# Delta attention, one head pair at a time: preparation work is moved from the recurrence into the levels, and the loop body is made longer

## The chip, the cores and the metric

The kernel runs on 1 core of one Trainium2 chip. The metric is the device time of one execution in microseconds (us). Before the change it is 6574.57 us, the median of 3 runs (6570.91 to 6575.32).

The engines are called PE (TensorE, matrix products), DVE (VectorE), ACT (ScalarE), POOL (GpSimd) and SP (the queue that issues most DMAs). "ps" is PSUM, eight banks that PE writes and that DVE and ACT read.

## The reference, cut to what matters

The program is a two-layer decoder over 4 sequences of 512 tokens. The change touches only the attention of the second layer, a gated delta rule with 16 heads of width 128:

```python
def _L1_attn_ref(hidden_states, Wq, Wk, Wv, conv_q_w, ..., Wfa, Wfb, dt_bias, Wb, Wga, Wgb, o_norm_w, Wo):
    q = short_conv(hidden_states @ Wq, conv_q_w)      # 4 taps in time, then silu
    k = short_conv(hidden_states @ Wk, conv_k_w)
    v = short_conv(hidden_states @ Wv, conv_v_w)
    g = (hidden_states @ Wfa @ Wfb).reshape(B, T, H, D)
    g = -jnp.exp(A_log) * jax.nn.softplus(g + dt_bias)
    beta = jax.nn.sigmoid(hidden_states @ Wb)
    q = l2norm(q) * D ** (-0.5);  k = l2norm(k)
    def step(S, inp):                                 # over 512 tokens
        qt, kt, vt, gt, bt = inp
        S = S * jnp.exp(gt)[..., :, None]
        u = (vt - einsum('bhk,bhkv->bhv', kt, S)) * bt[..., None]
        S = S + kt[..., None] * u[..., None, :]
        return S, einsum('bhk,bhkv->bhv', qt, S)
    go = (hidden_states @ Wga @ Wgb).reshape(B, T, H, D)
    o = rmsnorm(o, o_norm_w) * jax.nn.sigmoid(go)     # the out gate
    return o.reshape(B, T, H * D) @ Wo
```

## The kernel before, in words

**Units.** The attention is cut into 32 units. A unit is one head (of 16) and one half of the batch, that is two sequences (`NS = 2`, called streams s = 0 and 1), each cut into 4 chunks of 128 tokens (`TJ = 4`). While the main part of unit u is computed, the preparation of unit u+1 runs beside it. The queues of the engines are written out by hand: for each engine one loop over the units gives the order in which the pieces stand, and the engines meet only through semaphores that count up. Nothing reorders anything, so a piece that waits holds all that stands behind it on its engine.

**Preparation of a unit** (helpers with `prep` in the loops): `gates` (product for the decay), `gate_abs`, `gate_ln`, `gate_dec`, `gate_max`, `gate_sum` (softplus and exponential of it), six `project` pieces in the order k, k, q, q, v, v (one for each stream), each followed by `convolve` on DVE and `silu` on ACT. For k and q ACT also squares the result (`nsq`, `qsq`). `k_squares` on PE sums the squares of k over the channels, `k_norm` on ACT turns the sums into an inverse root by Ln and Exp, and `keys` on POOL multiplies k by it. `q_squares` and `q_sums` do the sums for q. `out_gate` on PE and `tanh` on ACT give the gate of the output. `diagonal` multiplies q and k of the same token, `v_turned` and `v_beta` turn v and scale it by beta.

**Main part of a unit**: seven levels, block widths 1, 2, 4 up to 64 (`LEVELS`), which build the inverse of a triangular matrix by doubling. In a level l, PE makes a product Y, turns T, makes the `pairs` of the next level and updates; ACT copies Y and the turned T (`N_`) out of PSUM; DVE masks and updates; POOL scales keys and queries by the decay (`scale`), and the pairs of level l+1 wait for the scaling of level l. Then the recurrence, `recur(u, 0)` to `recur(u, 3)`, one for each chunk, in which PE, DVE and ACT alternate in a chain through the state S: product with S, W on DVE, product for U, U copied by ACT, product for the new S, S on DVE. Last, `project_out` with `add_out` on DVE.

**Loop.** One call of `emit` writes one block with a queue for each engine. Before: one unit of preparation alone, a hardware loop of 7 rounds with 4 units each (`SUB = 4`), and a last block of 4 units of which 3 prepare. At the start of every block all semaphores are cleared and all engines meet at a barrier (`Signals.fresh`, its branch is L54).

**Shared places.** The small products of the preparation use two PSUM banks in turn: `misc(u, m)` is bank 6 or 7 by the parity of 11u + m, and the slots m are numbered in the order of use. A product into a slot must wait until the one before it in the same bank has been read. So, before, `out_gate` waits for the DVE reader of the gates (`p_max`), `q_squares` for `tanh` (`p_th`), `k_squares` for `tanh` and `q_sums`, and `diagonal` for the Ln of `k_norm` (`p_ln`).

Of the kernel before, what the change touches and what calls it, by code (L numbers as in the profile page):

```python
# [21 lines left out]
B, L, D = 4, 512, 512  # L22
# [855 lines left out]
def delta_attention(nc, C, W):  # L878
# [12 lines left out]
    with ExitStack() as ctx:  # L891
# [79 lines left out]
        NS, NCU, TU, SUB = 2, TJ * 2, 2 * L, 4  # L971
# [18 lines left out]
        gm, kn = nsq, qsq  # L990
# [11 lines left out]
        GT, OG, QS, KS, DG, VT, MISC = 0, 2, 4, 5, 7, 9, 11  # L1002
# [22 lines left out]
        def emit(h0, nmain, nprep, k0):  # L1025
# [19 lines left out]
            with nc.Block() as blk:  # L1045
# [35 lines left out]
                def _(pe):  # L1081
# [21 lines left out]
                    def out_gate(u):  # L1103
                        for s in range(NS):
                            pe.wait_ge(S["p_max"], NS * u + s + 1)
# [12 lines left out]
                    def k_squares(u):  # L1118
                        for s in range(NS):
                            pe.wait_ge(S["p_ksq"], NS * u + s + 1)  # L1120
                            if s == 0:
                                pe.wait_ge(S["p_th"], NS * u + NS)
                            else:
                                pe.wait_ge(S["p_qc"], u + 1)
# [3 lines left out]
                    def diagonal(u, s):  # L1128
                        pe.wait_ge(S["p_ln"], NS * u + s + 1)
# [152 lines left out]
                    for u in range(steps):  # L1282
# [5 lines left out]
                        if main:  # L1288
                            y0(u)
                            pairs(u, 1, LEVELS[1])  # L1290
                        if prep:
                            project(u, 0)
                        for l in range(1, LAST + 1):
                            if main:
                                level(u, l, LEVELS[l])
                            if prep and l < LAST:
                                project(u, l)
                        if prep:
                            out_gate(u)
                        if main:  # L1300
                            recur(u, 0)
                        if prep:
                            q_squares(u)
                        if main:
                            recur(u, 1)
                        if prep:
                            k_squares(u)
# [3 lines left out]
                        if prep:  # L1311
                            diagonal(u, 0)
                        if main:
                            turn(u, TJ - 1)
# [8 lines left out]
                def _(act):  # L1323
# [37 lines left out]
                    def k_norm(u):  # L1361
                        act.wait_ge(S["p_qs"], u + 1)
# [59 lines left out]
                    for u in range(steps):  # L1422
# [12 lines left out]
                        for l in range(3, LAST + 1):  # L1435
                            if main:
                                level(u, l, LEVELS[l])
                            if prep:
                                silu(u, l - 2)
                        if main:  # L1440
                            recur(u, 0)
                        if prep:
                            tanh(u)
                        if main:
                            recur(u, 1)
                        if prep:
                            silu(u, 5)
                        if main:
                            recur(u, 2)
# [1421 lines left out]
```

## Time and profile before

| | us |
|---|---|
| median of 3 runs | 6574.57 |
| profiled execution, its own time | 6568.53 |
| span of that execution on the core | 6566.7 |
| first unit starts in PE's main loops | 2140.56 |
| first products of the unit without preparation | 5116.18 |
| mean granted clock of TensorE over the span | 0.905 |

Busy time is 84% of the span on PE, 43% on DVE, 34% on ACT and 30% on POOL. The ends of matmuls are modelled and can cover a short wait, so PE's time is read here from starts of groups and from the idle times that the timeline names. "Granted clock" is the share of full speed at which TensorE was clocked; it takes two values, 1.00 (2.4 GHz) and 0.50 (1.2 GHz). An fp32 product stands in the trace as two matmuls, so the 4 products of one `project` piece are counted as x8.

### The profile page before, as it was taken

Reading aid. Unit: us, or ns where it says so; the run is one execution under the profiler, and the core shown is the slowest. Engines: PE = TensorE matmul, PEld = TensorE weight load, DVE = VectorE, ACT = ScalarE, POOL = GpSimd, SP = SyncE. Lnnn points to the kernel's source line nnn. Section 1 sums busy time; section 2 is a strip of 40 time slices with the busy share of each in tenths; the row PEclk is TensorE's granted clock in tenths of the full one; section 3 lists DMA queues with packets and bytes.
Section 4 is the critical chain, followed back from the end, with each engine's and each line's share of the span. In section 5 each row is a group of like instructions: output and inputs, shape, how many; then the busy total and the mean of one; then the engine's idle time right before and its main releaser. Section 6 shows DMA issues by size and latency. Waiting matters only on the chain. (4 is left out here: it accounts for less than half of the span.)

```text
span 6566.7 us, 101276 instructions
## 1 busy us (share of the span) xinstructions
PE 5487.7 (84%) x37850; PEld 3543.6 (54%) x37850; DVE 2835.7 (43%) x5984; ACT 2261.1 (34%) x5200; POOL 1984.5 (30%) x2881
## 2 busy tenths in 40 slices
PE   5788758886676888888888888888889799979998
PEld 3454444443333666656655665665566455557675
DVE  3354431112232555555555555555555466642112
ACT  3344431112113444444444344343434255531110
POOL 1132110000000554454455445445444443302001
PEclk9888879998787989989999899999999899979999
DMA  3000020000100000000000000000000100005554
GB/s 81 0 0 0 0 78 0 0 0 11 42 4 13 15 15 15 12 10 15 10 15 15 15 12 10 15 10 15 15 15 6 46 5 1 1 18 176 178 171 139
DMA packets 150744, 196.88 MB, mean 30 GB/s; under 512 B 36368, under 2 KB 104720, under 8 KB 150288
## 3 DMA queue, kind: packets, MB, share of 16 engines
q1 hardware_dynamic: 116048, 143.59, 7.0%
q10 hardware_dynamic: 29136, 30.54, 1.4%
q0 software_dynamic: 5120, 16.78, 0.8%
q8 instruction: 287, 4.70, 0.3%
q14 instruction: 153, 1.25, 0.1%
HBM read 154.06 MB, written 36.83 MB: 29 GB/s over the span
## 5 line engine op out<-in xcount | busy, mean ns | idle before, releaser
L1635 POOL TENSOR_TENSOR d_KQ<-d_KQ,d_dec 128x256 f32<-128x256 f32 x896 | 601.2, 692 | 686.5 <-PE ps L1169 640.7
L1099 PE MATMUL ps<-d_xT,d_wqkv 128*128 128x512 f32 x1536 | 747.1, 632 | 0.8 <-DVEq L1483 0.8
L1099 PEld LDWEIGHTS ps<-d_xT,d_wqkv 128*128 128x128 f32 x1536 | 290.0, 199 | 316.4 <-issue 300.9
L1481 DVE SCALAR_TENSOR_TENSOR d_conv<-ps,d_cw,d_conv 128x509 f32<-128x509 f32 (+2 forms) x576 | 431.2, 749 | 66.7 <-issue 37.6
L1169 PE MATMUL ps<-d_KQ,d_kS 128*64 128x64 f32 x6656 | 301.6, 233 | 162.0 <-POOLq L1638 93.2
L1506 DVE TENSOR_TENSOR d_M<-ps,d_maskf 128x256 f32<-128x256 f32 x448 | 189.8, 424 | 535.8 <-PE ps L1169 531.8
L1169 PEld LDWEIGHTS ps<-d_KQ,d_kS 128*64 128x64 f32 x6656 | 267.6, 145 | 208.2 <-POOLq L1638 103.8
L1670 POOL MEMSET d_M<- 128x1024 f32 x1 | 1.0, 951 | 1193.9 <-POOLq L54 1193.9
L2472 PE MATMUL ps<-e_xs,e_w 128*112 128x256 f32 x1472 | 321.5, 379 | 0.0
L1387 ACT ACTIVATE d_Y<-ps,d_rowm 128x256 f32<-128x256 f32 x256 | 119.8, 480 | 577.6 <-PE ps L1191 577.6
L608 PE MATMUL ps<-g_xT,g_w 128*128 128x512 f32 x704 | 307.7, 600 | 4.1 <-PEq L113 4.1
L1636 POOL TENSOR_TENSOR d_kS<-d_kS,d_dec 128x256 f32<-128x256 f32 x448 | 304.3, 679 | 0.0
L2472 PEld LDWEIGHTS ps<-e_xs,e_w 128*112 128x112 f32 x1472 | 260.5, 177 | 66.8 <-issue 11.3
L366 PE MATMUL ps<-ga_qb,ga_kS 128*128 128x256 f32 x896 | 230.1, 414 | 36.0 <-ACTq L436 35.0
L1279 PE MATMUL ps<-d_wo,d_kS 128*128 128x512 f32 x512 | 237.9, 608 | 13.4 <-DVE x L1580 11.8
L1269 PE MATMUL ps<-d_Ur,d_A 128*128 128x128 f32 x512 | 129.2, 343 | 138.0 <-ACT d_Ur L1411 138.0
L1654 POOL TENSOR_TENSOR d_kS<-d_kS,d_qsq 128x512 f32<-128x512 f32 x64 | 81.1, 1268 | 505.9 <-ACT d_qsq L1369 500.2
L1508 DVE COPY_PREDICATED d_A<-d_masku,ps 128x256 f32<-128x256 uint32 x448 | 231.0, 516 | 0.0
L608 PEld LDWEIGHTS ps<-g_xT,g_w 128*128 128x128 f32 x704 | 135.2, 193 | 174.7 <-issue 174.7
L2552 ACT ACTIVATE e_sl<-ps 112x256 f32<-112x256 f32 x124 | 47.6, 384 | 527.2 <-PE ps L2472 527.2
L366 PEld LDWEIGHTS ps<-ga_qb,ga_kS 128*128 128x128 f32 x896 | 177.9, 206 | 85.6 <-ACTq L436 60.9
L2486 PE MATMUL ps<-e_w,e_hT 112*128 112x512 f32 x496 | 217.8, 592 | 0.0
(426 smaller groups left out, 11252.4 us busy)
## 6 DMA issues: line engine op xcount, KB each, us to landing
e_w<-in_L_ffn_w SPq DMA_DIRECT2D x46, 896.0 KB, 7.8
e_w<-in_L_ffn_w ACTq DMA_DIRECT2D x23, 896.0 KB, 6.8
d_bdec<-scratch SPq DMA_DIRECT2D x32, 512.0 KB, 3.6
e_xr<-rows_in SPq DMA_DIRECT2D x23, 512.0 KB, 3.9
rows_out<-e_rows SPq DMA_DIRECT2D x23, 512.0 KB, 6.3
rows_in<-zero SPq DMA_DIRECT2D x2, 4096.0 KB, 13.8
g_w<-in_L_attn_W SPq DMA_DIRECT2D x2, 2816.0 KB, 19.3
x<-in_x SPq DMA_DIRECT2D x4, 1024.0 KB, 8.8
```

The lines of the kernel that those rows point to most:

```text
L366: mm = pe.matmul(ps[:, pair_bank(u, l, c // 2), a:a + 256], kS[:, u, P * c:P * c + P], qb[:, u, c, :, :].rearrange("p i t -> p (i t)"), st ...
L608: mm = pe.matmul(ps[:, 2 * (m % 2) + n, :], w[:, k, P * m:P * m + P], xT[:, k, :], start=(k == 0), stop=(k == KD - 1))
L1099: mm = pe.matmul(ps[:, 4 + J % 2, :], wqkv[:, n, k, :], xT[:, k, t:t + L], start=(k == 0), stop=(k == KD - 1))
L1169: mm = pe.matmul(bank[r, :, r.start // 2:r.stop // 2], kS[:, q, cc + r.start:cc + r.stop], t2, start=True, stop=True)
L1279: pe.matmul(ps[:, n % 4, :], kS[:, q, tokens(n)], wo[:, :], start=True, stop=True).then_inc(S["r_y"], 1)
L1481: dve.scalar_tensor_tensor(out[:, 3 - t:L], src[:, 0:L - 3 + t], cw[:, n, bass.ds(head(u), 1), t], out[:, 3 - t:L], ALU.mult, ALU.add)
L1506: dve.tensor_tensor(second(M_[:, cs, :], w), packed(bank[:, :, 0, :], w), packed(maskf[:, l, :].unsqueeze(1).broadcast_to((P, TJ, 64)), w) ...
L1508: dve.copy_predicated(second(A_[:, u % 2, cs, :], w), packed(masku[:, l, :].unsqueeze(1).broadcast_to((P, TJ, 64)), w), packed(bank[:, :, ...
L1635: pool.tensor_tensor(kq2[:, i], kq2[:, i], D1.broadcast_to((P, nblk, w)), ALU.mult)
L1636: pool.tensor_tensor(kf, kf, D2.broadcast_to((P, nblk, w)), ALU.mult)
L2472: mm = pe.matmul(ps[0:FP, 2 * (c % 2) + q, 0:TS], wt[:, k, FP * m:FP * m + FP], rhs, start=(k == 0), stop=(k == KD - 1))
L2486: mm = pe.matmul(ps[:, 4 + j, :], hT[:, n % 2, m, P * j:P * j + P], w2[w][:, m, :], start=(m == 0), stop=(m == FM - 1))
```

## The change: what it does, and the diff

Three things change, all in the one function.

1. Order. On PE the first two `project` pieces come as a unit begins, one before `pairs` of level 1 and one before level 1, and the other four follow levels 1 to 4 (before, one stood ahead of level 1 and five followed levels 1 to 5). `k_squares` stands behind level 3, `out_gate` behind level 5, and `q_squares` ahead of the recurrence. On ACT `k_norm` stands between levels 4 and 5, and `silu` and `tanh` all stand ahead of the recurrence. On DVE the convolutions move one place forward with the projections, and `q_sums` ahead of the recurrence. On POOL `keys` is split: the multiplication by the norm stands behind the scaling of level 5, the rest (`beta_keys`) behind level 6. `diagonal` of stream 0 stands between `recur` 1 and 2 on PE and DVE.
2. Slots and waits. The PSUM slots are renumbered in the new order, and with them three waits change. The norm of k no longer shares a tile with the squares of q (`gm = kn = nsq`).
3. Loop. `SUB` is 8: a hardware loop of 3 rounds with 8 units, and a last block of 8 units of which 7 prepare.

```diff
-        NS, NCU, TU, SUB = 2, TJ * 2, 2 * L, 4
+        NS, NCU, TU, SUB = 2, TJ * 2, 2 * L, 8
-        gm, kn = nsq, qsq
+        gm = kn = nsq
-        GT, OG, QS, KS, DG, VT, MISC = 0, 2, 4, 5, 7, 9, 11
+        GT, KS, OG, QS, DG, VT, MISC = 0, 2, 4, 6, 7, 9, 11
...
                     def out_gate(u):
-                            pe.wait_ge(S["p_max"], NS * u + s + 1)
+                            pe.wait_ge(S["p_ln"], NS * u + s + 1)
...
                     def k_squares(u):
-                            if s == 0:
-                                pe.wait_ge(S["p_th"], NS * u + NS)
-                            else:
-                                pe.wait_ge(S["p_qc"], u + 1)
+                            pe.wait_ge(S["p_max"], NS * u + s + 1)
...
                     def diagonal(u, s):
-                        pe.wait_ge(S["p_ln"], NS * u + s + 1)
+                        if s == 0:
+                            pe.wait_ge(S["p_th"], NS * u + NS)
+                        else:
+                            pe.wait_ge(S["p_qc"], u + 1)
```

PE's loop over the units:

```diff
                         if main:
                             y0(u)
+                        if prep:
+                            project(u, 0)
+                        if main:
                             pairs(u, 1, LEVELS[1])
                         if prep:
-                            project(u, 0)
+                            project(u, 1)
                         for l in range(1, LAST + 1):
                             if main:
                                 level(u, l, LEVELS[l])
-                            if prep and l < LAST:
-                                project(u, l)
-                        if prep:
-                            out_gate(u)
-                        if main:
-                            recur(u, 0)
+                            if prep and l <= 4:
+                                project(u, l + 1)
+                            if prep and l == 3:
+                                k_squares(u)
+                            if prep and l == 5:
+                                out_gate(u)
                         if prep:
                             q_squares(u)
                         if main:
+                            recur(u, 0)
                             recur(u, 1)
                         if prep:
-                            k_squares(u)
+                            diagonal(u, 0)
```

On ACT:

```diff
                     def k_norm(u):
-                        act.wait_ge(S["p_qs"], u + 1)
...
                             gate_dec(u)
                             silu(u, 0)
-                        for l in range(3, LAST + 1):
-                            if main:
-                                level(u, l, LEVELS[l])
-                            if prep:
-                                silu(u, l - 2)
+                            silu(u, 1)
```

On POOL, and the loop over the blocks:

```diff
+                            if prep and l == 5:
+                                keys(u)
                         if prep:
+                            beta_keys(u)
                             half_tanh(u)
-                            keys(u)
...
-        with nc.Fori(0, H // 2 - 1) as i:
-            emit(2 * i, SUB, SUB, 1)
-        emit(H - 2, SUB, SUB - 1, 1)
+        with nc.Fori(0, 2 * H // SUB - 1) as i:
+            emit(SUB // 2 * i, SUB, SUB, 1)
+        emit(H - SUB // 2, SUB, SUB - 1, 1)
```

PE, start of a unit, before. L1143 is `v_turned` of the unit before, L1169 are the pairs of levels 0 and 1, L1089 `gates`, L1179 the turned mask, L1099 a projection, L1191 the Y product of level 1:

```order
L1143 MATMUL ps<-ident,d_vb 128x128 x8
L1169 MATMUL ps<-d_KQ,d_kS 64x2x32 x16
L1089 MATMUL ps<-d_f1T,d_wfg 128x512 x2
L1179 MATMUL ps<-ident,d_M 128x128 x8
L1169 MATMUL ps<-d_KQ,d_kS 64x2x32 x16
L1099 MATMUL ps<-d_xT,d_wqkv 128x512 x4
L1191 MATMUL ps<-d_T,d_M 64x64 x16
```

The same stretch in the changed kernel:

```order
L1143 MATMUL ps<-ident,d_vb 128x128 x8
L1169 MATMUL ps<-d_KQ,d_kS 64x2x32 x16
L1089 MATMUL ps<-d_f1T,d_wfg 128x512 x2
L1179 MATMUL ps<-ident,d_M 128x128 x8
L1099 MATMUL ps<-d_xT,d_wqkv 128x512 x4
L1169 MATMUL ps<-d_KQ,d_kS 64x2x32 x16
L1099 MATMUL ps<-d_xT,d_wqkv 128x512 x4
L1191 MATMUL ps<-d_T,d_M 64x64 x16
```

One projection now stands between the two sets of pairs, and a second behind them.

PE, from the last projection of a unit to the second chunk of the recurrence, before. L1196 to L1230 are level 6 (L1211 turns the keys), L1107 is `out_gate`, L1256 to L1269 chunk 0 of the recurrence, L1114 `q_squares`:

```order
L1099 MATMUL ps<-d_xT,d_wqkv 128x512 x4
L1196 MATMUL ps<-d_T,d_M 64x64 x8
L1202 MATMUL ps<-ident,d_T 128x128 x8
L1211 MATMUL ps<-ident,d_kS 128x128 x8
L1230 MATMUL ps<-d_N,d_Y 64x64 x8
L1107 MATMUL ps<-d_g1T,d_wfg 128x512 x2
L1256 MATMUL ps<-d_vb,d_N 128x128 x2
L1267 MATMUL ps<-d_Ur,d_M 128x128
L1269 MATMUL ps<-d_Ur,d_A 128x128
L1267 MATMUL ps<-d_Ur,d_M 128x128
L1269 MATMUL ps<-d_Ur,d_A 128x128
L1114 MATMUL ps<-ones,d_qsq 128x2 x8
```

The same stretch in the changed kernel:

```order
L1227 MATMUL ps<-d_Y,d_N 32x32 x16
L1107 MATMUL ps<-d_g1T,d_wfg 128x512 x2
L1196 MATMUL ps<-d_T,d_M 64x64 x8
L1202 MATMUL ps<-ident,d_T 128x128 x8
L1211 MATMUL ps<-ident,d_kS 128x128 x8
L1230 MATMUL ps<-d_N,d_Y 64x64 x8
L1114 MATMUL ps<-ones,d_qsq 128x2 x8
L1256 MATMUL ps<-d_vb,d_N 128x128 x2
L1267 MATMUL ps<-d_Ur,d_M 128x128
L1269 MATMUL ps<-d_Ur,d_A 128x128
L1267 MATMUL ps<-d_Ur,d_M 128x128
L1269 MATMUL ps<-d_Ur,d_A 128x128
```

Between levels 5 and 6 the out gate stands where a projection stood, and `q_squares` has moved ahead of chunk 0.

ACT, levels 4 to 6, before. L1387 and L1392 copy Y of levels 4, 5 and 6, L1398 copies the turned T, L1348 is silu, L1353 the square of q:

```order
L1387 ACTIVATE d_Y<-ps,d_rowm 128x16x16 x2
L1398 COPY d_N<-ps 128x32x8 x2
L1348 ACTIVATE d_KQ<-d_conv 128x512
L1353 ACTIVATE d_qsq<-d_KQ 128x512
L1392 COPY d_Y<-ps 32x4x32 x4
L1398 COPY d_N<-ps 128x16x16 x2
L1348 ACTIVATE d_KQ<-d_conv 128x512
L1353 ACTIVATE d_qsq<-d_KQ 128x512
L1392 COPY d_Y<-ps 64x4x64 x2
```

The same stretch in the changed kernel, where silu is L1349, the square of q L1354, and L1365 and L1369 are the Ln and the Exp of `k_norm`:

```order
L1387 ACTIVATE d_Y<-ps,d_rowm 128x16x16 x2
L1398 COPY d_N<-ps 128x32x8 x2
L1365 ACT_TABLE_LOAD
L1365 ACTIVATE d_nsq<-ps,eps 128x512 x2
L1369 ACT_TABLE_LOAD
L1369 ACTIVATE d_nsq<-d_nsq 128x512 x2
L1392 COPY d_Y<-ps 32x4x32 x4
L1398 COPY d_N<-ps 128x16x16 x2
L1349 ACT_TABLE_LOAD
L1349 ACTIVATE d_KQ<-d_conv 128x512
L1354 ACTIVATE d_qsq<-d_KQ 128x512
L1349 ACTIVATE d_vb<-d_conv 128x512
```

`k_norm` with its two table loads now stands ahead of the Y copy of level 5, and a third load brings silu back. A unit has seven table loads instead of five; the seventh stands ahead of the Exp of `gate_abs`.

## Rows read from the trace of the kernel before

**Rows 1.** First line of the page: busy time, share of the span, instructions.

```profile
PE 5487.7 (84%) x37850; PEld 3543.6 (54%) x37850; DVE 2835.7 (43%) x5984; ACT 2261.1 (34%) x5200; POOL 1984.5 (30%) x2881
```

**Rows 2.** Windows: stretch, its length, busy of each engine, PEclk, DMA share, GB/s.

```profile
2140.56:5116.18 2975.62, 2611.87 (x25048) 1811.48 (x25048) 1613.67 (x3286) 1227.90 (x2908) 1438.42 (x2108) 0.92 0.04 13
2428.30:2531.40 103.10, 85.71 (x810) 59.83 (x808) 52.42 (x108) 40.50 (x98) 46.75 (x69) 0.90 0.01 4
2531.40:2623.30 91.90, 82.83 (x810) 57.24 (x808) 52.03 (x106) 38.85 (x92) 46.06 (x69) 0.93 0.08 23
2623.30:2717.50 94.20, 82.56 (x813) 56.33 (x809) 52.08 (x107) 39.72 (x96) 46.42 (x69) 0.95 0.03 9
```

**Rows 3.** Timeline of PE, a unit's start: start, length, instruction, count, idle before.

```profile
2622.22 1.16 PE L1169 MATMUL ps<-d_KQ,d_kS 128*64 128x64 f32 x32
2623.31 2.04 PE L1089 MATMUL ps<-d_f1T,d_wfg 128*128 128x512 f32 x4
2630.17 1.00 PE L1169 MATMUL ps<-d_KQ,d_kS 128*64 128x64 f32 x16 [2.90 <-POOLq L1638]
2631.10 5.01 PE L1099 MATMUL ps<-d_xT,d_wqkv 128*128 128x512 f32 x8
2636.04 1.15 PE L1191 MATMUL ps<-d_T,d_M 64*64 64x64 f32 x32
```

**Rows 4.** Timeline of PE, levels 4 to 6 of that unit.

```profile
2659.09 1.15 PE L1191 MATMUL ps<-d_T,d_M 64*64 64x64 f32 x32
2667.17 0.69 PE L1196 MATMUL ps<-d_T,d_M 32*32 32x32 f32 x32
2675.48 1.14 PE L1196 MATMUL ps<-d_T,d_M 64*64 64x64 f32 x16
```

**Rows 5.** Timeline of PE, from that unit's out gate to its output projection.

```profile
2679.83 1.98 PE L1107 MATMUL ps<-d_g1T,d_wfg 128*128 128x512 f32 x4
2685.17 1.95 PE L1114 MATMUL ps<-ones,d_qsq 128*128 128x2 f32 x16 [1.62 <-ACT d_sg L1358]
2702.57 0.79 PE L1269 MATMUL ps<-d_Ur,d_A 128*128 128x128 f32 x2 [4.45 <-ACT d_Ur L1411]
2704.01 1.75 PE L1134 MATMUL ps<-d_KQ,d_kS 128*128 128x128 f32 x8
2711.87 3.70 PE L1279 MATMUL ps<-d_wo,d_kS 128*128 128x512 f32 x8 [1.11 <-DVE x L1580]
```

**Rows 6.** Timeline of ACT, that unit: copies of level 4, then k_norm.

```profile
2660.86 0.81 ACT L1398 COPY d_N<-ps 128x256 f32<-128x256 f32 x2
2697.30 1.28 ACT L1365 ACT_TABLE_LOAD   x1
2701.22 1.15 ACT L1369 ACTIVATE d_qsq<-d_qsq 128x512 f32<-128x512 f32 x2
```

**Rows 7.** Timeline of PE, the last unit: recurrence without any preparation in it.

```profile
5158.70 0.93 PE L1256 MATMUL ps<-d_vb,d_N 128*128 128x128 f32 x4
5160.53 0.81 PE L1245 MATMUL ps<-d_St,d_KQ 128*128 128x128 f32 x4
5163.48 0.87 PE L1245 MATMUL ps<-d_St,d_KQ 128*128 128x128 f32 x4
5169.15 0.77 PE L1237 MATMUL ps<-ident,d_Y 128*128 128x128 f32 x2
5170.37 7.13 PE L1279 MATMUL ps<-d_wo,d_kS 128*128 128x512 f32 x16 [0.45 <-DVE d_kS L1546]
```

**Rows 8.** Windows, columns as in rows 2.

```profile
2688.40:2691.80 3.40, 3.40 (x15) 3.02 (x14) 0.86 (x3) 1.19 (x5) 0.00 (x0) 0.50 0.00 0
2203.70:2210.50 6.80, 6.80 (x33) 6.80 (x34) 1.53 (x6) 0.80 (x3) 1.04 (x1) 0.50 0.28 84
5135.70:5177.50 41.80, 38.55 (x502) 30.18 (x501) 20.88 (x56) 15.04 (x53) 19.24 (x35) 1.00 0.01 2
```

**Rows 9.** Waits in the attention: engine, line waited for, us in total, times, longest.

```profile
PE ps L1169 <- PEq L54: 44.8, 8, 6.7
```

More of the change, by code:

```diff
@@ L1310, in _ @@
                             recur(u, 3)
-                        if prep:
-                            diagonal(u, 0)
-                        if main:
                             turn(u, TJ - 1)
@@ L1434, in _ @@
                             silu(u, 0)
-                        for l in range(3, LAST + 1):
-                            if main:
-                                level(u, l, LEVELS[l])
-                            if prep:
-                                silu(u, l - 2)
+                            silu(u, 1)
                         if main:
-                            recur(u, 0)
+                            level(u, 3, LEVELS[3])
                         if prep:
-                            tanh(u)
+                            silu(u, 2)
                         if main:
[L1445 to L1449, printed above, removed]
+                            level(u, 4, LEVELS[4])
                         if prep:
@@ L1452, in _ @@
                         if main:
-                            recur(u, 3)
+                            level(u, 5, LEVELS[5])
+                        if prep:
+                            silu(u, 3)
+                            silu(u, 4)
+                        if main:
+                            level(u, 6, LEVELS[6])
+                        if prep:
+                            silu(u, 5)
+                            tanh(u)
+                        if main:
+                            for c in range(TJ):
+                                recur(u, c)
                         if prep:
@@ L1592, in _ @@
                             mask(u, 1, LEVELS[1])
+                        if prep:
+                            convolve(u, 0)
                         for l in range(1, LAST + 1):
@@ L1598, in _ @@
                                 update(u, l, LEVELS[l])
-                            if prep:
-                                convolve(u, l - 1)
+                            if prep and l < LAST:
+                                convolve(u, l)
                                 if l == 1:
                                     gate_sum(u)
-                        if main:
-                            recur(u, 0)
                         if prep:
@@ L1607, in _ @@
                         if main:
-                            for c in range(1, TJ):
-                                recur(u, c)
+                            recur(u, 0)
+                            recur(u, 1)
                         if prep:
@@ L1612, in _ @@
                         if main:
+                            recur(u, 2)
+                            recur(u, 3)
                             gate(u, TJ - 1)
@@ L1655, in keys, with beta_keys @@
                             pool.drain().then_inc(S["p_kn"], 1)
+                    def beta_keys(u):
                         for s in range(NS):
```

## The prediction, made before the changed kernel was run

> **What bounds the kernel now.** I read the page first: PE is busy for 84% of the span, all others for under half [rows 1]. That sum hides short waits, so the windows come next. From the first pairs of the first unit to the first pairs of the last one there are 31 units in 2975.62 us, 96.0 us each with the block starts, at a granted clock of 0.92 [rows 2]. A unit inside a block takes 94.2 us, the one that ends a block 103.1, the one that begins a block 91.9 [rows 2]. Last comes PE's timeline of one unit, which has three places where the matrix engine stands still.
>
> As a unit begins, PE has the second half of the pairs of level 1 to issue and waits 2.90 us for POOL's scaling of level 0; a wait of 0.4 us stands before the first half. The clock is then down, and one projection takes 5.01 us where it takes 3.6 at full clock [rows 3]. In the levels PE does not wait: levels 4 and 5 take 8.1 us each with their projection (2659.09 to 2667.17, 2667.17 to 2675.48 with 0.4 of wait), of which 3.6 is the projection [rows 4]. In the tail, `q_squares` waits 1.62 us for ACT's tanh, then chunk 3 of the recurrence waits 4.45 us for the copy of U, which on ACT stands behind `k_norm`; and the output projection waits 1.11 us for DVE [rows 5]. So a unit is bound by PE's own order of work, with some 10 us of waits in it, and not by any engine's sum.
>
> **The clock.** It falls after the first two waits of the tail and after the one at the start: 3.4 us at 0.50 in the unit shown, 6.8 us in others [rows 8]. The three falls cost what the sum below adds and removes.
>
> **The part at the start.** Before: pairs of level 0 at 2622.22, level 1 at 2636.04, 13.8 us with one projection in it [rows 3]. After: a projection stands between the two sets of pairs, so the 3.6 us of it cover the 0.4 + 2.9 us of POOL's scaling (the pairs would be ready at 2630.2, and PE now comes to them at about 2629.9). With no idle there, the clock has no reason to fall, which gives back 0.5 x 3.4 = 1.7. So 13.8 - 3.3 - 1.7 = 8.8, plus the second projection 3.6: 12.4 us.
>
> **The levels.** Level 1 with a projection is 8.1 less the turning of T, 1.2: 6.9. Levels 2, 3 and 4 stay at 8.1. Level 3 gets `k_squares`, 4 products of the width of the out gate, 1.8 us (that piece starts at 2679.83 and has length 1.98, of which the last 0.2 overlaps) [rows 5]. Level 5 loses its projection (8.3 - 3.6 = 4.7) and gets the out gate, 1.8. Level 6 is 2675.48 to 2679.83, 4.35 [rows 4, 5]. One new wait: ACT now does both silus of k ahead of the Y copy of level 3 (1.4 us more in front of it, against 0.9 us of slack), and the turned T of level 3 comes 0.5 us late. Sum with the start: 12.4 + 6.9 + 3 x 8.1 + 1.8 + 0.5 + 4.7 + 1.8 + 4.35 = 56.8.
>
> What `k_norm` costs here: its two table loads, Ln and Exp take from 2697.30 to 2701.22 + 1.15, 5.1 us [rows 6]. ACT has ended the copies of level 4 at 2661.67, PE's Y of level 5 starts at 2667.17, and ACT's copy 0.5 later [rows 4, 6]: 6 us of room for 5.1. I take it as hidden by PE's pairs of level 5, update and projection, with 0.9 us to spare. If that cover is gone, every us of it is paid 31 times. The multiplication by the norm on POOL (2.7 us) then stands ahead of the scaling of level 6, which is needed only for the turned keys, three groups later: hidden, at most 1 us if not. DVE has 6.2 to 7.5 us of work in an 8.1 us level: hidden. `silu` of q and v (3.3 us with the third load) has 5 us between levels 5 and 6.
>
> The Trainium skill, page "ScalarE: Activation LUTs", section "What ACT_TABLE_LOAD costs", puts a switch of table at 1.283 us of load plus about 1.38 us of drain. The trace does not agree: the Ln row of this case follows its load directly, since load, Ln, load and Exp fit into 5.1 us [rows 6]. By the page `k_norm` would take 7.8, 1.8 us more than its room, and the total 56 us more than mine.
>
> **The tail.** Last unit: the recurrence without anything in it takes 1.83 us from its first product to the next chunk, 2.95 for chunk 1, and from 5163.48 to the last turn at 5169.15 5.7 for chunks 2 and 3 [rows 7]. Added: `q_squares` 1.8 [rows 5], and ahead of it a wait for tanh, which now stands behind the last copies of level 6, silu and drain: about 1.0 us (1.6 now, bounds 0 and 2.5). `diagonal` of stream 0 between chunks 1 and 2: 1.7 [rows 5], and 0.3 for DVE, which does its part ahead of W. After the last product: the turn 0.75, `diagonal` 1.7, the output projection 7.1 [rows 7] without the 1.11 of wait (POOL's power comes at once, because `keys` is no longer ahead of it), `v_turned` 1.0. Sum: 1.0 + 1.8 + 1.8 + 2.95 + 1.7 + 0.3 + 5.7 + 0.75 + 1.7 + 7.1 + 1.0 = 25.8. The whole unit at full clock is 82.6 us.
>
> **Clock in the tail.** The wait for tanh and `q_squares`, whose products have two columns, stay together and are followed by a recurrence. Before, the clock falls there in each unit. I keep one fall: where it lasts 3.4 us it stretches one chunk by 1.2 us; where it lasts 6.8 it also doubles `q_squares`, 2.9. Of the 31 falls there 19 are of the longer kind, mean 2.2. The second fall followed the 4.45 us wait, and goes with it. Unit: 82.6 + 2.2 = 84.8, taken as 84.9.
>
> The Trainium skill, page "TensorE: Matmul & The Clock Gate", section "Part 1: The HAM clock gate (the "warmup" mystery)", says that the reduced rate is the default and only activity lifts it. That speaks against this change, which takes `out_gate` and `k_squares` out of a thinly used recurrence. The trace has the case: in the last unit, with nothing between its chunks, the clock is 1.00 for 41.8 us [rows 8].
>
> **The loop.** Seven of the block starts lie within the 31 units, three after. One costs (103.1 + 91.9) - 2 x 94.2 = 6.6 us; PE stands 6.7 us each time [rows 2, 9]. After the change it hides no wait at the unit's start any more, so 7.5 each. More code in a block I take as free: nothing in PE's timeline waits for code, and the trace of before can't show it for the longer block; bounds 0 and 3 us a unit on the three starts alone, under 10.
>
> The preparation alone, ahead of the first block, no longer ends with the 5.1 us of `k_norm`: between 0 and 5.1 gained, 3 taken. Of the last unit nothing changes.
>
> **Sum.** 31 x 84.9 + 3 x 7.5 = 2654.4 against 2975.6: 321 less, with 3 of the preparation 324. The profiled execution took 6568.5, so 6244.5; the median of the runs lies 6 above it: 6250 us, 4.9% faster.
>
> **Rivals.**
> - ACT is late in the levels. For it: a unit has two table loads more (2.6 us), `k_norm` has under 1 us to spare, and the level 3 copy is late already. Against it: ACT is idle for over half of the time. Price 4 us a unit: 31 x 4 = 124, so 6374.
> - The clock does not fall at all. For it: in the last unit it stays up, and the wait is shorter. Against it: the low part with `q_squares` is there before too, and the clock fell each time. 31 x 2.3 = 71 less: 6179.
> - The recurrence waits behind `q_squares`. Before, chunk 0 was ahead of it; now the chain last convolution, silu, tanh, `q_squares` stands in front of everything. If the last convolution ends late on DVE, that wait is 4 us instead of 1: 31 x 3 = 93, so 6343.
> - Slower: the clock stays at its lower level from the wait for tanh to the end of the output projection. PE-bound groups there (1.8 + 3.4 + 7.1 + 1.0 = 13.3) double, and four chunks take 1.2 more each: 18 us, unit 100.6, 31 x 100.6 + 22.5 - 2975.6 = +165, 6740. It decides from 11 us lost to the clock per unit. Against it: the row at 1.00. The rule of the Trainium skill's page "TensorE: Matmul & The Clock Gate" cited above would give this case.
> - The moves do nothing and only the four block starts count: 27 less, 6547.
>
> **Chances.** My forecast 0.62 (its own range 6195 to 6305), ACT late 0.14, clock up 0.10, the wait at `q_squares` 0.08, slower 0.04, loop alone 0.02. The likeliest is 6250. The range goes from the clock case to the two delays, 6180 to 6355, and leaves out part of ACT's case and the last two. A change within 0.2%, 13 us, can't be told from none here; half of the loop's case, with dearer block starts, lies there. Faster 0.95, same 0.01, slower 0.04.
>
> **What would show it.** Right: units of 84 to 86 us between the first products of two units, no wait before the pairs of level 1, none in chunk 3, ACT's Exp of `k_norm` ending before Y of level 5, one fall of the clock per unit, before or in chunk 1. Wrong: a PE wait for `d_Y` or `d_N` at levels 3 to 6, a wait of over 2 us before `q_squares`, a second fall of the clock, or block starts of over 10 us.

## The result, and the profile after

The changed kernel takes 6134.7 us, the median of 4 runs (6129.24 to 6140.07), against 6574.94 before (4 runs). The ratio is 0.9331, with a 95% interval of 0.9314 to 0.9347: 440 us less, where 324 were forecast. The time lies below the stated range. The profiled execution took 6129.24 us, 439.3 less than the one before; forecast for it were 6244.5, so 115 us are to be explained.

First line of the page of the changed kernel, columns as in [rows 1]:

```profile
PE 5326.1 (87%) x37850; PEld 3423.5 (56%) x37850; DVE 2843.8 (46%) x5984; ACT 2348.2 (38%) x5264; POOL 1989.6 (32%) x2881
```

As many matmuls as before take 162 us less of busy time. That is not less work: TensorE ran less of the time at 1.2 GHz (the windows below).

Windows of the changed kernel, columns as in [rows 2]: the 31 units, then a unit with a fall of the clock, one without, one that ends a block and one that begins one.

```profile
2136.32:4675.64 2539.32, 2453.15 (x25049) 1695.13 (x25049) 1621.05 (x3286) 1312.73 (x2970) 1443.20 (x2108) 0.97 0.05 15
2301.70:2384.00 82.30, 80.12 (x812) 55.66 (x808) 52.21 (x107) 42.35 (x98) 46.52 (x69) 0.96 0.07 20
2384.00:2463.70 79.70, 77.38 (x813) 52.74 (x809) 52.27 (x107) 42.47 (x98) 46.63 (x69) 1.00 0.03 10
2707.50:2797.20 89.70, 80.80 (x810) 56.36 (x808) 52.66 (x108) 43.26 (x100) 46.89 (x69) 0.93 0.02 5
2797.20:2878.40 81.20, 78.89 (x810) 54.45 (x808) 51.87 (x106) 41.56 (x94) 46.25 (x69) 0.97 0.09 26
```

Against [rows 2] the 31 units take 436.3 us less, 14.1 us each, and the granted clock has gone from 0.92 to 0.97. A unit without a fall takes 79.7 us. A mean unit, block starts left out, takes 81.2 us. The block start shown costs (89.7 + 81.2) less two mean units, 8.5 us; the three starts within the 31 units cost 7.3 us on average.

The timeline of PE in the unit that has no fall, columns as in [rows 3] ("..." stands for rows left out). It answers to [rows 3], [rows 4] and [rows 5]:

```profile
2384.03 2.04 PE L1089 MATMUL ps<-d_f1T,d_wfg 128*128 128x512 f32 x4
2386.78 3.60 PE L1099 MATMUL ps<-d_xT,d_wqkv 128*128 128x512 f32 x8
2390.31 1.30 PE L1169 MATMUL ps<-d_KQ,d_kS 128*64 128x64 f32 x32
2395.17 1.15 PE L1191 MATMUL ps<-d_T,d_M 64*64 64x64 f32 x32
...
2410.13 1.15 PE L1191 MATMUL ps<-d_T,d_M 64*64 64x64 f32 x32
...
2418.12 1.88 PE L1122 MATMUL ps<-d_nsq,ones 128*128 128x512 f32 x4
2419.93 1.15 PE L1191 MATMUL ps<-d_T,d_M 64*64 64x64 f32 x32
...
2428.01 0.69 PE L1196 MATMUL ps<-d_T,d_M 32*32 32x32 f32 x32
...
2434.60 1.14 PE L1196 MATMUL ps<-d_T,d_M 64*64 64x64 f32 x16
...
2439.90 1.95 PE L1114 MATMUL ps<-ones,d_qsq 128*128 128x2 f32 x16 [0.88 <-ACT d_sg L1359]
2441.71 0.69 PE L1256 MATMUL ps<-d_vb,d_N 128*128 128x128 f32 x4
...
2443.53 0.81 PE L1245 MATMUL ps<-d_St,d_KQ 128*128 128x128 f32 x4
...
2446.48 1.06 PE L1134 MATMUL ps<-d_KQ,d_kS 128*128 128x128 f32 x8
2447.37 0.61 PE L1245 MATMUL ps<-d_St,d_KQ 128*128 128x128 f32 x4
...
2448.51 0.71 PE L1256 MATMUL ps<-d_Wr,d_N 128*128 128x128 f32 x4 [0.31 <-DVE d_Wr L1559]
...
2453.22 0.78 PE L1237 MATMUL ps<-ident,d_Y 128*128 128x128 f32 x2
2453.83 1.06 PE L1134 MATMUL ps<-d_KQ,d_kS 128*128 128x128 f32 x8
2454.74 7.03 PE L1279 MATMUL ps<-d_wo,d_kS 128*128 128x512 f32 x16
```

The pairs of level 1 (2390.31) come in one piece, without a wait. In this unit three of PE's waits are left, 0.88 us for tanh, 0.39 for the turned T of level 5 and 0.31 for W. The reader should look at 2446.48 and 2447.37: `diagonal` of one stream, 8 matmuls, keeps PE for 0.89 us. In [rows 5] the same 8 show a length of 1.75, under the lower clock; from start to start they kept PE for 1.59 us there.

ACT in another unit of the changed kernel: the copies of level 3, and what stands between levels 4 and 5:

```profile
2490.76 0.82 ACT L1387 ACTIVATE d_Y<-ps,d_rowm 128x256 f32<-128x256 f32 x2
2491.54 0.81 ACT L1398 COPY d_N<-ps 128x256 f32<-128x256 f32 x2
...
2501.33 0.81 ACT L1398 COPY d_N<-ps 128x256 f32<-128x256 f32 x2
2502.16 1.28 ACT L1365 ACT_TABLE_LOAD   x1
2503.45 1.27 ACT L1365 ACTIVATE d_nsq<-ps,eps 128x512 f32<-128x512 f32 x2
2504.79 1.28 ACT L1369 ACT_TABLE_LOAD   x1
2506.09 1.15 ACT L1369 ACTIVATE d_nsq<-d_nsq 128x512 f32<-128x512 f32 x2
2508.13 1.08 ACT L1392 COPY d_Y<-ps 32x128 f32<-32x128 f32 x4 [0.89 <-PE ps L1196]
```

`k_norm` ends at 2507.24 and ACT then waits 0.89 us for PE, as forecast (0.9).

### The profile page after: what moved, and what is told of

It is laid out like the page before. It is cut to its first block and busy times, and to the rows that moved or that the text cites. A ratio compares the mean times of both kernels' runs of the same rounds, so it can differ in the third digit from the quotient of the medians.

```text
span 6127.4 us, 101046 instructions
## 1 busy us (share of the span) xinstructions
PE 5326.1 (87%) x37850; PEld 3423.5 (56%) x37850; DVE 2843.8 (46%) x5984; ACT 2348.2 (38%) x5264; POOL 1989.6 (32%) x2881
## 5 line engine op out<-in xcount | busy, mean ns | idle before, releaser
L1099 PE MATMUL ps<-d_xT,d_wqkv 128*128 128x512 f32 x1536 | 706.5, 603 | 0.8 <-DVEq L1486 0.8
L1099 PEld LDWEIGHTS ps<-d_xT,d_wqkv 128*128 128x128 f32 x1536 | 276.5, 190 | 291.0 <-issue 277.5
L1169 PE MATMUL ps<-d_KQ,d_kS 128*64 128x64 f32 x6656 | 295.2, 231 | 47.2 <-PEq L54 18.4
L1169 PEld LDWEIGHTS ps<-d_KQ,d_kS 128*64 128x64 f32 x6656 | 263.8, 143 | 107.4 <-issue 94.9
L1387 ACT ACTIVATE d_Y<-ps,d_rowm 128x256 f32<-128x256 f32 x256 | 115.8, 476 | 540.9 <-PE ps L1191 540.8
L608 PEld LDWEIGHTS ps<-g_xT,g_w 128*128 128x128 f32 x704 | 135.1, 192 | 174.5 <-issue 174.5
L1279 PE MATMUL ps<-d_wo,d_kS 128*128 128x512 f32 x512 | 225.1, 592 | 0.4 <-DVE d_kS L1549 0.4
L504 POOL TENSOR_TENSOR ga_qS<-ga_qS,ga_dec 128x512 f32<-128x512 f32 x16 | 20.3, 1269 | 626.1 <-ACT ga_dec L424 624.2
L2771 POOL DMA_INDIRECT e_xn<-rows_out,e_posu x32 | 32.3, 1011 | 563.6 <-DMA rows_out<-e_rows 534.0
```

The source lines that it names most:

```text
L608: mm = pe.matmul(ps[:, 2 * (m % 2) + n, :], w[:, k, P * m:P * m + P], xT[:, k, :], start=(k == 0), stop=(k == KD - 1))
L1099: mm = pe.matmul(ps[:, 4 + J % 2, :], wqkv[:, n, k, :], xT[:, k, t:t + L], start=(k == 0), stop=(k == KD - 1))
L1169: mm = pe.matmul(bank[r, :, r.start // 2:r.stop // 2], kS[:, q, cc + r.start:cc + r.stop], t2, start=True, stop=True)
L1279: pe.matmul(ps[:, n % 4, :], kS[:, q, tokens(n)], wo[:, :], start=True, stop=True).then_inc(S["r_y"], 1)
```

## The experiments

Each line of the table is the median of its runs, the ratio to the kernel before with its interval, and, from the trace of one execution, the time of the 31 units with the mean granted clock in it. "Low" is the time in that stretch at 1.2 GHz, added up over the trace; a fall of 3.4 us over the first products of the first unit, which most of these kernels have, is not counted. The experiments ran in three rounds, each with its own runs of the kernel before (medians 6579.34 for e1 to e4, 6571.05 for e5 to e8, 6572.24 for e9, e10 and e12), and the ratios are to those. Where the intervals of two rows overlap, the difference of their medians is not told from nothing by the runs.

| | median us | ratio | 31 units us | clock | low us |
|---|---|---|---|---|---|
| before | 6574.94 | 1 | 2975.6 | 0.92 | 495 |
| changed kernel | 6134.70 | 0.9331 [0.9314, 0.9347] | 2539.3 | 0.97 | 150 |
| e1 loop of 8 alone | 6563.11 | 0.9975 [0.9963, 0.9986] | 2967.5 | 0.92 | 492 |
| e2 new order alone | 6159.67 | 0.9353 [0.9338, 0.9369] | 2577.3 | 0.96 | 188 |
| e3 before, one projection early | 6517.38 | 0.9899 [0.9882, 0.9915] | 2926.5 | 0.93 | 410 |
| e4 changed, start undone | 6298.00 | 0.9566 [0.9550, 0.9582] | 2713.8 | 0.94 | 324 |
| e5 changed, ACT work put back | 6335.90 | 0.9640 [0.9624, 0.9656] | 2742.9 | 0.94 | 324 |
| e6 as e5, PE kept busy | 6271.06 | 0.9541 [0.9525, 0.9557] | 2682.3 | 0.97 | 137 |
| e7 sums of q behind chunk 0 | 6092.01 | 0.9265 [0.9250, 0.9281] | 2501.1 | 0.99 | 68 |
| e8 diagonal at the end | 6146.48 | 0.9350 [0.9334, 0.9365] | 2556.4 | 0.96 | 212 |
| e9 blocks of 16 | 6125.05 | 0.9320 [0.9301, 0.9339] | 2524.3 | 0.97 | 137 |
| e12 e7 and e9 together | 6083.22 | 0.9252 [0.9233, 0.9272] | 2487.5 | 0.99 | 58 |
| e10 norm of k doubled in the levels | 6359.86 | 0.9676 [0.9660, 0.9692] | 2758.1 | 0.93 | 376 |

**The loop and the order apart (e1, e2).** e1 is the kernel before with

```diff
-        NS, NCU, TU, SUB = 2, TJ * 2, 2 * L, 4
+        NS, NCU, TU, SUB = 2, TJ * 2, 2 * L, 8
-        with nc.Fori(0, H // 2 - 1) as i:
-            emit(2 * i, SUB, SUB, 1)
-        emit(H - 2, SUB, SUB - 1, 1)
+        with nc.Fori(0, 2 * H // SUB - 1) as i:
+            emit(SUB // 2 * i, SUB, SUB, 1)
+        emit(H - SUB // 2, SUB, SUB - 1, 1)
```

> The kernel before with nothing changed but the loop: 3 rounds of 8 units instead of 7 of 4. Theory (a block start costs what the trace of before shows, 6.6 to 8.4 us): four fewer starts, 27 to 33 us less, about 6545. Rival (the gain beyond my forecast, 115 us, comes from the longer loop, by starts or code that cost far more than PE's 6.7 us of idle): 140 us less or more, under 6440.

Measured: 6563.11 us, 16 less than before (interval 9 to 24). So a block start was worth 4 us, less than forecast. PE's waits in e1 show why:

```profile
PE ps L1169 <- POOLq L1638: 100.4, 61, 2.9
PE ps L1169 <- PEq L54: 18.4, 4, 6.8
```

The same two in the kernel before are 93.2 us in 58 waits for POOL, and the 44.8 us of [rows 9]:

```profile
PE ps L1169 <- POOLq L1638: 93.2, 58, 2.9
```

PE stands 26.4 us less at the barriers and 7.2 us more for POOL (and 2.8 more for DVE at the output projection): a unit that follows a barrier has less of the other waits. The rival, a loop worth 140 us, falls.

e2 is the changed kernel with `SUB` back at 4.

> The changed kernel with the loop of before (7 rounds of 4 units): the new order alone. Theory: 4 block starts of 8 us more than the changed kernel, about 6168, so that the order makes over 90% of the gain. Rival (longer loop makes the surplus): 6270 or more.

Measured: 6159.67 us, 25 more than the changed kernel by the medians. By the ratios, each to its own round, it is 0.0022, some 14 us, and the intervals overlap. The new order makes the gain, 6.5% of the 6.7%. A block start is worth 4 to 6 us here. In the 31 units PE stands 41.2 us at barriers in e2 and 16.1 in the changed kernel, which fits the 6; that a start costs more in the new order than in the old one is not shown.

**The start of a unit (e3, e4).** e3 moves one piece in the kernel before, e4 undoes that piece in the changed one:

```diff
                         if main:
                             y0(u)
+                        if prep:
+                            project(u, 0)
+                        if main:
                             pairs(u, 1, LEVELS[1])
-                        if prep:
-                            project(u, 0)
```

and e4:

```diff
                         if main:
                             y0(u)
-                        if prep:
-                            project(u, 0)
-                        if main:
                             pairs(u, 1, LEVELS[1])
                         if prep:
+                            project(u, 0)
                             project(u, 1)
```

> The kernel before with one piece moved: the first projection stands ahead of the pairs of level 1 on PE. Theory (a wait of PE costs itself and the fall of the clock behind it): 3.3 us of wait and 1.7 us of clock in each of 31 units, 155 us less, 6420, and the total time at the lower clock in the attention falls by about a third. Rival (the clock falls somewhere else instead, only the wait is won): 102 us less, 6473. Rival (the wait comes back at the pairs of level 2): under 50 us less.

> The changed kernel with that one piece undone: pairs of level 1 first, then both projections. Theory (wait and clock): 31 x 5.0 = 155 us more than the changed kernel, 6290, a fall of the clock per unit at its start. Rival (wait alone): 102 more, 6237. If the two projections behind the pairs let POOL run ahead later on, less than 100.

Measured: e3 6517.38 us, a gain of 62 us, none of the three forecasts exactly and nearest to the last. PE's timeline of e3, where L1191 is the Y product of level 1 and L1169 behind it are the pairs of level 2:

```profile
2617.29 3.60 PE L1099 MATMUL ps<-d_xT,d_wqkv 128*128 128x512 f32 x8
2620.82 1.30 PE L1169 MATMUL ps<-d_KQ,d_kS 128*64 128x64 f32 x32
2622.66 0.68 PE L1191 MATMUL ps<-d_T,d_M 64*64 64x64 f32 x16 [0.54 <-DVE d_A L1509]
2623.55 0.68 PE L1191 MATMUL ps<-d_T,d_M 64*64 64x64 f32 x16 [0.20 <-DVE d_A L1509]
2624.21 0.69 PE L1169 MATMUL ps<-d_KQ,d_kS 128*64 128x64 f32 x16
2626.87 0.69 PE L1169 MATMUL ps<-d_KQ,d_kS 128*64 128x64 f32 x16 [1.98 <-POOLq L1639]
```

The wait of 2.90 us has gone, and 1.98 us of it come back one level later, with 0.7 us for DVE's mask. Added up over the attention, in e3:

```profile
PE ps L1169 <- POOLq L1639: 66.0, 34, 2.9
PE ps L1191 <- DVE d_A L1509: 24.3, 62, 0.7
```

Together these are 90.3 us, against 93.2 before. So the wait was split in pieces and hardly shortened, and most of the gain must be the clock: the low time falls from 495 to 410 us, a sixth where a third was forecast, and the falls that begin in the 15 us behind `gates` go from 22 to 6. One projection covers POOL once. In the changed kernel, which has a second one behind the pairs, PE does not wait for POOL in the 31 units at all; so both projections at the start are needed, as far as these two orders show.

e4 took 6298.00 us, 163 more than the changed kernel (155 forecast). PE's waits for POOL in it, over the whole attention (us in all, times, the longest):

```profile
PE ps L1169 <- POOLq L1641: 102.2, 61, 2.9
```

Of these, 97.6 us lie in the 31 units, 3.1 a unit. The 31 units take 174.5 us more than in the changed kernel in the profiled execution, which was 7 us above the median. So 65 us by the medians and 77 in the trace, 2.1 to 2.5 a unit, go beyond the wait; with them the low time rises from 150 to 324 us, and 27 falls begin at a unit's start where the changed kernel has none.

**The wait in the recurrence, and the clock by itself (e5, e6).** e5 puts ACT work of the size of `k_norm` back where it stood:

```diff
                             for c in range(TJ):
                                 recur(u, c)
+                                if prep and c == 2:
+                                    idle_norm(u)
...
+                    def idle_norm(u):
+                        act.wait_ge(S["p_qs"], u + 1)
+                        for s in range(NS):
+                            act.activation(qsq[:, own(s)], qsq[:, own(s)], ACT.Ln, bias=C.eps6[:, 0:1])
+                        act.drain()
+                        for s in range(NS):
+                            act.activation(qsq[:, own(s)], qsq[:, own(s)], ACT.Exp, scale=-0.5)
```

e6 adds products on PE in chunk 3, ahead of the product with S:

```diff
+                        if fill and c == TJ - 1:
+                            pe.wait_ge(S["p_qc"], u + 1)
+                            for n in range(4):
+                                pe.matmul(misc(u, DG + 1), C.ones[:, :], xT[:, n, 0:L], start=True, stop=True)
```

> The changed kernel with work of the size of the norm of k put back on ACT where it stood before, between chunks 2 and 3 of the recurrence: Ln and Exp with their table loads on the squares of q, which nobody reads any more then (5.0 us, result unchanged). Theory (a wait of PE costs itself and a fall of the clock): PE waits 4.4 us for the copy of U and the clock falls once more in each unit, together 6.0 to 6.5 us a unit, about 195 more than the changed kernel, 6330. Rival (the wait alone): 4.4 x 31 = 138 more, 6272.

> The same as e5, and PE makes four products 512 columns wide (3.6 us, written to a PSUM bank that is free then, and overwritten) while it would wait for the copy of U. The length of the chain through ACT is the same, only PE is not idle in it. Theory (it is PE's idleness that lets the clock fall): the second fall goes, and the run lies 1.6 to 2 us a unit, 50 to 60 us, below e5, about 6275. Rival (the clock part is not from this wait, or a fall costs nothing there): the same time as e5 within 15 us, or more by what the added products push back.

Measured: e5 6335.90 us, 201 more than the changed kernel; e6 6271.06, 136 more. The two kernels' waits for the copy of U, in the order e5, e6 (us in all, times, the longest):

```profile
PE ps L1269 <- ACT d_Ur L1419: 139.7, 31, 4.5
```

```profile
PE ps L1273 <- ACT d_Ur L1423: 34.5, 31, 1.1
```

And one unit of each at chunk 3 (in e6 the added products are L1262):

```profile
2562.63 0.43 PE L1264 MATMUL ps<-d_St,d_KQ 128*128 128x128 f32 x2
2567.56 0.80 PE L1269 MATMUL ps<-d_Ur,d_A 128*128 128x128 f32 x2 [4.50 <-ACT d_Ur L1419]
```

```profile
2550.45 3.60 PE L1262 MATMUL ps<-d_xT,ones 128*128 128x512 f32 x8
2553.88 0.38 PE L1268 MATMUL ps<-d_St,d_KQ 128*128 128x128 f32 x2
2555.38 0.49 PE L1273 MATMUL ps<-d_Ur,d_A 128*128 128x128 f32 x2 [1.11 <-ACT d_Ur L1423]
```

The length of the chain through ACT is nearly the same in both: from the product before to the product that needs U (2562.63 to 2567.56, 4.93 us; 2550.45 to 2555.38, 4.93 us). But e6 is 65 us faster although PE has 3.6 us more to do in each unit. The last products of e5 have length 0.80 where those of e6 have 0.49. What is left of e6 over the changed kernel, 136 us, is the 4.4 us of the forecast's wait alone (138). The windows of the 31 units, e5 and e6:

```profile
2140.21:4883.08 2742.87, 2516.01 (x25049) 1740.41 (x25049) 1626.11 (x3286) 1426.68 (x3128) 1442.73 (x2108) 0.94 0.05 14
```

```profile
2136.38:4818.64 2682.26, 2562.38 (x25297) 1737.84 (x25297) 1619.74 (x3286) 1426.78 (x3128) 1442.80 (x2108) 0.97 0.05 14
```

So a wait of PE of 4.5 us costs 6.6, and the 2.1 above it are the clock. That is shown by itself: idle PE, not the late copy, makes it. The low time is 324 us in e5 and 137 in e6. The Trainium skill's rule that activity lifts the reduced rate (page "TensorE: Matmul & The Clock Gate", section "Part 1: The HAM clock gate (the "warmup" mystery)") agrees with this pair.

**The rest of the clock (e7, e8).** e7 moves `q_squares` on PE, and `q_sums` on DVE, behind `recur(u, 0)`:

```diff
-                        if prep:
-                            q_squares(u)
                         if main:
                             recur(u, 0)
+                        if prep:
+                            q_squares(u)
+                        if main:
                             recur(u, 1)
```

e8 moves `diagonal(u, 0)` on PE and DVE from between `recur` 1 and 2 to behind `recur(u, 3)`.

> The changed kernel with the sums of q moved back behind chunk 0 of the recurrence, on PE and DVE; tanh stays ahead of the recurrence on ACT. Theory (PE's order decides, and chunk 0 can cover the 0.9 us wait for tanh and the sums the wait for the state): 0.9 to 1.4 us a unit less, 28 to 43 us, about 6100. Rival (as before the change, the products of two columns between idle stretches let the clock fall in each unit): 0 to 20 us more.

> The changed kernel with the product of q and k of stream 0 moved from between chunks 1 and 2 to behind chunk 3, as before the change. Theory (it fills PE's 0.3 to 0.5 us wait for the last turn, and DVE's part no longer delays W by 0.3): 0.6 us a unit less, 19 us, about 6115. Rival (POOL multiplies the queries of stream 0 ahead of the power that the output's addition waits for, so the output projection waits): 0.5 to 1 us a unit more, 6150 to 6165.

Measured: e7 6092.01 us, 43 less than the changed kernel. PE then waits 0.5 us for U in chunk 0 instead of 0.88 for tanh (15.7 us in all against 27.3), a unit without a fall takes 79.4 us, and the time at the lower clock falls from 150 to 68 us: most of what is won is clock. The rival expected falls in each unit; there are 16 in 31. PE's wait for U in e7, and the window of its 31 units:

```profile
PE ps L1267 <- ACT d_Ur L1412: 15.7, 31, 0.5
```

```profile
2142.36:4643.44 2501.08, 2426.02 (x25049) 1659.75 (x25049) 1618.67 (x3286) 1306.75 (x2970) 1443.08 (x2108) 0.99 0.05 15
```

e8 took 6146.48 us, 12 more, where 19 less were forecast; the intervals of the ratios overlap, so the 12 us are not told from nothing, but the 19 less did not come. Its fastest unit is as short as in the changed kernel (79.4 us), and PE's wait for W (9.7 us in the 31 units) is gone. The rival's wait at the output projection is there, but small: 5.9 us in all. What neither forecast named is the clock: the time at the lower clock is 212 us in this trace against 150. It looks as if the product between chunks 1 and 2 was worth more as filling than it cost as work; that rests on one trace of each kernel. The 31 units of e8, with the clock at 0.96:

```profile
2140.05:4696.46 2556.41, 2479.55 (x25048) 1723.57 (x25048) 1619.02 (x3286) 1314.76 (x2970) 1444.25 (x2108) 0.96 0.05 15
```

**Longer blocks, and the best order (e9, e12).** Only `SUB` changes, to 16; e12 has e7's order as well.

> The changed kernel with blocks of 16 units. Theory (a block start costs the 4 to 6 us that e1 and e2 measured, and longer code costs nothing): one block start within the 31 units instead of three, 8 to 13 us less, about 6124. Rival (the code of a longer block has to be fetched and is waited for): more than the changed kernel, 6145 or over.

> The sums of q behind chunk 0 (e7) and blocks of 16 units (e9) together, the best order found. Theory: both gains add, 6080, a unit of 79.4 us, under 20 falls of the clock. Rival: the gain of the longer block is lost in the noise of the clock's falls, 6092.

Measured: 6125.05 and 6083.22 us. Both are 9 to 10 us below the kernels with blocks of 8, as forecast, but the intervals of the ratios overlap, so this step is not told from nothing. PE's waits at barriers in the 31 units fall by 11 to 13 us (16.1 to 4.9 from the changed kernel to e9, 17.9 to 4.9 from e7 to e12), as much as the medians. Longer code does not cost anything that can be seen. e12 is the fastest kernel found: 0.9252 of before, and 0.992 of the changed kernel by the medians.

**The cover of `k_norm` (e10).**

```diff
                             k_norm(u)
+                            for n in range(2):
+                                act.drain()
+                                for s in range(NS):
+                                    act.activation(spare[:, own(s)], dec[:, par(u), own(s)], (ACT.Ln, ACT.Exp)[n])
```

> The changed kernel with the ACT work of the norm of k doubled in its new place between levels 4 and 5: Ln and Exp with two table loads once more (5.1 us, on the decays, into a tile that nobody reads). It asks what hides k_norm. Theory (PE's pairs, update and projection hide it with 0.9 us to spare, which the changed kernel's trace shows as ACT's wait): PE waits 4.2 us at level 5 and the clock falls once more, 5.9 us a unit, 183 more than the changed kernel, 6318. Rival (the levels have more room than that, since ACT can be late without PE waiting): under 100 more. Rival (wait, no fall of the clock, since the levels keep PE busy around it): 130 more, 6265.

Measured: 6359.86 us, 225 more than the changed kernel. PE's wait at level 5:

```profile
PE ps L1170 <- ACT d_N L1399: 140.1, 31, 4.5
```

The changed kernel has 12.1 us of that wait (0.4 a unit), so 128 are new, 4.1 a unit against 4.2 forecast. The 31 units take 218.8 more; 91 us, 2.9 a unit, are the clock, more than the 1.7 forecast. The low time rises from 150 to 376 us. The cover was 0.9 us, as the trace said, and behind it ACT is paid in full.

## Why the prediction was right or wrong

The mechanism was right and two sizes were off: the unit at full clock and the clock in the tail. Of the 115 us by which the profiled execution was faster than forecast, some 93 are in the unit at full clock (82.6 forecast, 79.7 measured, 31 times, with the rounding of 84.8 to 84.9), 22 in the clock, 1 in the preparation ahead of the first block. The block starts came out as forecast, at 7.3 us for 7.5.

- **The step that failed most: `diagonal` in the tail, "1.7".** I took the length of a group that ran at the lower clock (2704.01, in [rows 5]) for its price at full clock, in a sum that I said was at full clock. It is 0.89. With two in each unit that is 1.6 us x 31 = 50 us, the largest single error. Most of it is the clock (1.59 us from start to start against 0.89), the rest is that a length in the trace, whose end is modelled, reaches past the next start. The second diagonal of the same unit, which ran at full clock, had length 1.06; I had it and did not use it.
- **The late T of level 3, "0.5 us late", did not come.** Level 3 with its projection and `k_squares` takes 9.80 us (2410.13 to 2419.93), 10.4 forecast. ACT starts its Y copies late (2490.76, with PE's Y product at 2489.76, against 0.7 us behind it in level 4), but then runs the copies of Y and T without the pause that level 4 has between them, and ends T 2.6 us behind the start of PE's Y product, as in level 4. A late start of an engine that has pauses later is not a late end. 0.6 us a unit, 18 us.
- Small terms, 0.1 to 0.2 us each, made up the rest of the unit: the start 12.2 for 12.4, the projection of the output 6.9 for 7.1, the last turn 0.6 for 0.75, the last two chunks 5.85 for 6.0.
- **The clock in the tail, "2.2 a unit".** I took the falls of before over as they were. The price of one fall was right: units with 3.4 us at the lower clock take 1.2 us more than the 79.7, those with 6.8 take 2.6. Their number and length were not. The mean unit is 81.2 us, 1.5 above the one without a fall: behind the wait for tanh the clock falls in 26 of 31 units (31 before), and 13 of these falls are of the longer kind (19 before). e7 shows that this is not fixed: with `q_squares` elsewhere the low time is 68 us. Of the changed kernel itself the trace shows only that the wait ahead of `q_squares` had shrunk from 1.62 to 0.88 us; that this made the falls rarer was not tested by itself.
- **Right:** the projection between the pairs covers POOL, with 163 us for 155 (e4). The wait behind `k_norm` with its fall is worth 201 us for 195 (e5), of which 65 us are the clock, for 50 to 60 (e6). The third wait, for DVE at the output projection, is gone, but it was smaller than one unit made it look: the 1.11 us of [rows 5] are the longest of 23, 11.8 us in all. `k_norm` is hidden with 0.9 us to spare (e10). `q_squares` waits 0.88 us for 1.0. Inside a block, a unit of the changed kernel has only waits of PE under 1 us left.
- **The loop:** what a start adds to its two units was forecast at 7.5 us and is 7.3. What taking starts away brings is less, 4 us each in the old order (e1) and 4 to 6 in the new one (e2). For before, the 6.6 came out high because the unit of 94.2 us was a short one: the units inside blocks take 92.5 to 95.6, 95.0 on average, which gives 5.0. For longer code, bounded at 10 us, e9 shows no cost.
- **Rivals.** ACT late in the levels: it did not occur, but e10 shows the price if it had. The clock up for good, 6179: nearer than mine, and still 45 too slow, since it rested on the same 82.6. Slower through the clock: the opposite occurred. The longer wait at `q_squares`: no. The loop alone, 27 us: e1 gives 16. The waits of POOL are another price read from one unit: 3.3 us x 31 is 102, in e3's and e4's forecasts, and the kernel before has 93.2 in all.
- **The range** reached to 6180 by the clock alone. I gave the unit at full clock no width downwards, although `diagonal` was read from a row at the lower clock and the start of the unit was worked out from rows at both.

From e4 and e5 together, 163 + 201 = 364 us of the 415 that the order brings (before to e2) are the two waits with their clock, if the two add up, which no run shows. For the other 51 the traces have 11.8 us of PE's wait for DVE at the output projection and 23 less for tanh (50.1 to 27.3), less 9.7 for the new wait for W; the rest would be clock, and no run took these alone. The traces of the 31 units, before against changed, agree with the split: all of PE's waits together fall from 346 to 65 us, 281 of the 436 us won, and the other 155 go with 345 us less at the lower clock.

## What to carry to other kernels

Before a duration enters a sum, look up the granted clock at its place: a matmul group read while the clock is low shows up to twice its price (here 1.59 us for 0.89), and a sum that calls it full clock comes out too long. Before a wait is multiplied by the number of units, add it up over all of them: 1.11 us in one unit was 0.4 on average. Where one engine's hand-written order bounds the kernel, pay attention to who fills its waits: work moved into a wait wins the wait and the clock behind it, here 1.5 to 1.8 times the wait, and the next consumer of the same slow engine may need a filling too (e3). A small product inside a thin stretch may be worth more there than at the end, where it would fill a shorter wait (e8, one trace).

## What the runs showed of the hardware that was not expected

- A wait of PE costs more than its length: 4.5 us cost 6.6 in the recurrence (e5), 3.1 us cost 5.3 to 5.6 at the start (e4), 4.1 us cost 7.1 in level 5 (e10). The surplus is 2.1, 2.1 to 2.5 and 2.9 us; it does not grow with the wait in these three places. That it is the clock is shown by a pair of runs for the first (e5, e6); for the others the low time rises with it.
- More work made the kernel faster: 4 products of 512 columns, 3.6 us in each unit, took 65 us off e5.
- A wait split in pieces cost less than one of the same length: in e3 PE's waits for POOL and the mask add up to 90.3 us against 93.2 before, and the kernel is 62 us faster, with 85 us less at the lower clock.
- 0.4 us less of wait and another place for eight products of two columns more than halved the time at the lower clock (e7, 150 to 68 us). With a product of 0.9 us moved from within the recurrence to its end it was 62 us higher (e8), in one trace.
